# Graph attention with its block loop written out: log-adjacency as a matmul, first block's edge products built beside its tiles, next block's first tile inside the sums

**Trace summary.** The page is one execution under the profiler, slowest core; times in us unless marked ns, Lnnn a source line. Parts: engine busy times, 40 slices in busy tenths (PEclk is TensorE's granted clock), DMA queues, the critical chain, the costliest instruction groups (busy, mean ns, idle before and its releaser), DMA issues. The chain is left out here.

```text
span 3125.1 us, 41589 instructions
## 1 busy us (share of the span) xinstructions
PE 2441.4 (78%) x11798; PEld 1372.6 (44%) x11798; DVE 1664.2 (53%) x5210; ACT 1143.4 (37%) x2075; POOL 333.9 (11%) x383
## 2 busy tenths in 40 slices
PE   5663000397989953979797977989999999999997
PEld 3331000264534431454544536764444466654445
DVE  5667888654531167666565663224554454444346
ACT  2220000023312231454544545546654454443345
POOL 0000000010125001010101011002310110000000
PEclk9999999998999966989898988999999999999998
DMA  4000000001112001000000000000000000000003
GB/s 142 1 1 1 0 0 0 0 0 28 47 70 99 0 0 49 1 1 0 0 0 0 0 0 0 0 14 27 0 14 0 0 28 0 0 14 0 0 0 108
DMA packets 20235, 50.25 MB, mean 16 GB/s; under 512 B 3344, under 2 KB 12304, under 8 KB 17616
## 3 DMA queue, kind: packets, MB, share of 16 engines
q1 hardware_dynamic: 18064, 41.15, 3.8%
q0 software_dynamic: 2112, 8.39, 0.8%
HBM read 34.86 MB, written 14.68 MB: 16 GB/s over the span
## 5 line engine op out<-in xcount | busy, mean ns | idle before, releaser
L1815 PE MATMUL ps<-T,wx 128*128 x2832 | 624.9, 379 | 9.8 <-DMA wx<-in_l_wx 9.8
L1860 ACT ACTIVATE gate<-ps,lstm_bias,lstm_scale 128x512 f32<-128x512 f32 (+1 forms) x504 | 358.1, 723 | 428.9 <-PE ps L1826 356.5
L1815 PEld LDWEIGHTS ps<-T,wx 128*128 128x128 f16 (+1 forms) x2832 | 307.8, 109 | 320.9 <-issue 103.1
L1826 PE MATMUL ps<-state,wh 128*128 128x512 f16 (+1 forms) x1728 | 322.4, 346 | 0.0
L1826 PEld LDWEIGHTS ps<-state,wh 128*128 128x128 f16 x1728 | 168.9, 98 | 147.8
L1053 PE MATMUL ps<-T,l_w 128*128 (+1 forms) x512 | 224.9, 592 | 1.0 <-DVE l_hstat L1151 1.0
L1925 POOL COPY T<-state 128x512 f16 (+1 forms) x144 | 115.6, 865 | 861.9 <-DVE state L1909 861.9
L1894 DVE TENSOR_TENSOR gate<-gate 128x512 f32<-128x512 f32 (+1 forms) x72 | 44.0, 610 | 296.7 <-ACT gate L1860 288.6
L282 PE MATMUL ps<-tab,big 64*64 64x64 f32 x12 | 2.7, 324 | 247.9 <-DVE big L521 247.9
L1907 DVE SCALAR_TENSOR_TENSOR gate<-gate 128x512 f32<-128x512 f32 (+1 forms) x144 | 98.9, 687 | 127.3 <-ACT gate L1870 127.3
L1053 PEld LDWEIGHTS ps<-T,l_w 128*128 128x128 f32 x512 | 96.1, 190 | 116.6 <-issue 107.1
(11 more groups left out here) (429 smaller groups left out, 4171.0 us busy)
## 6 DMA issues: line engine op xcount, KB each, us to landing
X<-in_x POOLq DMA_DIRECT2D x4, 2048.0 KB, 21.7
out<-end_done SPq DMA_DIRECT2D x16, 512.0 KB, 2.9
split_raw<-in_l_split SPq DMA_DIRECT2D x16, 384.0 KB, 3.1
split_raw<-in_l_split SPq DMA_DIRECT2D x6, 1024.0 KB, 4.9
split<-split_halves SPq DMA_DIRECT2D x6, 1024.0 KB, 3.8
wx<-split SPq DMA_DIRECT2D x3, 1024.0 KB, 4.8
wh<-split SPq DMA_DIRECT2D x3, 1024.0 KB, 4.9
log_a<-in_adj_row SPq DMA_DIRECT2D x1, 2048.0 KB, 9.8
```

Of the source, the lines that this page charges most:

```text
L1815: mm = pe.matmul(bank, weight, x, start=k == 0 and a + b == 0, stop=t == 0 and k == 1 and (p == 1 or a == 1))
L1826: mm = pe.matmul(gate_bank(c, q), w_h[:, a, k, col:col + P], state[last][:, b, k, 0:C], start=False, stop=k == 1 and a == 1)
L1860: ins = nc.scalar.activation(gate[c][q][:, 0:C], ps[:, (c * 4 + q) * 512:(c * 4 + q) * 512 + C], ACT.Tanh if q == 2 else ACT.Sigmoid, bias ...
```

**Timings so far.**

| | before |
|---|---|
| median of three runs | 3128.14 us (3127.46 to 3129.56) |
| profiled execution, its time / span | 3126.89 / 3125.1 us |
| TensorE (PE) busy in the span | 2441.4 us, 78% |
| VectorE (DVE) / ScalarE (ACT) / GpSimd (POOL) busy | 1664.2 / 1143.4 / 333.9 us |
| mean granted TensorE clock | 0.955 |

**Task.**

```python
Xq = (H @ W_lin.T).reshape(bt, n, h, dh);  Xv = (H @ W_val.T).reshape(bt, n, h, dh)
e = einsum('behd,hd->beh', leaky_relu(Xq[:, src] + Xq[:, dst], 0.2), a)
e = e + log(A0[src, dst] + EPS)[None, :, None]
e_t = e.transpose(1, 0, 2)
ex = exp(e_t - segment_max(e_t, src)[src])
attn = ex / segment_sum(ex, src)[src]
Y = segment_sum(attn[..., None] * Xv[:, dst].transpose(1, 0, 2, 3), src)
out = Y @ W_out.T
x = layernorm(x + out)
```

**Modification.**

- The loop over the four blocks, and the loops over tiles inside it, are written out in Python; the copies of the tile to `xs` on GpSimd are gone, TensorE transposes `X` itself.
- The setup ahead of the first block keeps only the one-hot node rows, a 64 x 64 count and a 64 x 64 logarithm. `pairs` is made by VectorE in 16 quarter pieces, one behind each of the first block's 16 tiles; the per-edge counts follow every second tile from the ninth on. The logarithm is taken in the fifth tile, split into three bf16 parts and sent through HBM into three rows.
- Those rows are added by one more matmul with three partitions at the head of each dense product, so VectorE no longer adds the logarithm; the maximum and the subtraction read PSUM.
- Transposes of chunk k come one chunk later, and a fourth softmax buffer is there.
- The sums are eight products with 64 x 64 outputs on half of the partitions, straight from `value` and `attn`, in place of four with 128 x 128 outputs on staged copies: the staging on ScalarE (2 instructions for each tile) and on GpSimd is gone.
- The row statistics come one and two tiles behind the addition, without the copy.
- Within the sums of a block, the first tile of the next one is normalised, transposed, multiplied and split (`LEAD` = 9).

```diff
+    LEAD = BT - 7
+    PIECES = 4
-                sp.dma_start(log_a[:, :], io["adj_row"].broadcast_to([P, N * N])).then_inc(adj_in, 16)
+                sp.dma_start(log_a[:, :], io["adj"]).then_inc(adj_in, 16)
+                sp.wait_ge(log_parts_in, 1)
+                sp.dma_start(io["log_parts"].rearrange("j n m -> n j m"), log_part[:, :, :]).then_inc(log_kept, 16)
+                sp.wait_ge(log_kept, 16)
+                sp.dma_start(log_rows[:, :], io["log_parts"].rearrange("j n m -> j (n m)")).then_inc(log_rows_in, 16)
             @block.gpsimd
-                pair_edges(pool, EC - 1)
-                        pool.tensor_copy(xs[:, :], m.X[:, bass.ds(q * BT + t, 1), :]).then_inc(xs_in, 1)
-                            pool.tensor_copy(vs[s], value[:, bass.ds(i * 2 + s, 1), :]).then_inc(staged, 1)
             @block.tensor
-                for k in range(CHUNKS):
-                    for e in range(EC):
-                        mm = pe.matmul(bank(k), ones[:, :], pairs[:, e, k * 512:(k + 1) * 512],
-                                       start=e == 0, stop=e == EC - 1)
+                for e in range(EC):
+                    mm = pe.matmul(bank(2)[0:N, 0:N], at_node[:, 0, e, :], at_node[:, 1, e, :],
+                                   start=e == 0, stop=e == EC - 1)
+                def dense(v):
+                    k = v % CHUNKS
+                    if k > 1:
+                        pe.wait_ge(less_max, v - 1)
+                    pe.matmul(bank(k % 2), ones[0:3, :], log_rows[:, k * 512:(k + 1) * 512], start=True, stop=False)
+                    for j in range(3):
+                        for e in range(EC):
+                            mm = pe.matmul(bank(k % 2), part[j][:, e, :], pairs[:, e, k * 512:(k + 1) * 512],
+                                           start=False, stop=j == 2 and e == EC - 1)
+                def sums(u):
+                    t = u % BT
+                    if t > 1:
+                        pe.wait_ge(yt_in, (u - 1) * 2)
+                    for c in range(2):
+                        for h in range(2):
+                            for b in range(2):
+                                rows_b = slice(b * N, (b + 1) * N)
+                                mm = pe.matmul(bank(2 + 2 * b + t % 2)[h * N:(h + 1) * N, c * N:(c + 1) * N],
+                                               value[rows_b, t, (2 * c + h) * N:(2 * c + h + 1) * N],
+                                               attn[rows_b, c, t, h, :], start=True, stop=True)
                     for k in range(CHUNKS):
                         if k + 2 < CHUNKS:
-                            dense(k + 2)
-                        turn_weights(k)
+                            dense(q * CHUNKS + k + 2)
+                        if k:
+                            turn_weights(q * CHUNKS + k - 1)
+                    turn_weights(q * CHUNKS + CHUNKS - 1)
+                    sums(first)
+                    for t in range(1, BT):
+                        sums(first + t)
+                        output(first + t - 1)
+                        if q + 1 < BLOCKS:
+                            if t == LEAD:
+                                turn(after)
+                            if t == LEAD + 2:
+                                queries_values(after)
+                            if t == LEAD + 4:
+                                turn(after + 1)
+                    output(after - 1)
             @block.scalar
+                        if q == 0 and t == 4:
+                            act.wait_ge(odds_in, 1)
+                            nc.scalar.activation(log_a[:, :], log_a[:, :], ACT.Ln).then_inc(log_in, 1)
             @block.vector
-                        tt(x, bank(k % 2).rearrange("p (n m) -> p n m", m=N),
-                           log_a[:, k * 512:(k + 1) * 512].rearrange("p (n m) -> p n m", m=N), ALU.add)\
-                            .then_inc(dense_in, 1)
+                    link(total(top, dense_k, AX, largest))
+                    tt(x, dense_k, top[:, :, None].broadcast_to([P, NODES, N]), ALU.subtract).then_inc(less_max, 1)
+                    for t in range(BT):
+                        if t + 1 < BT:
+                            split_queries(first + t + 1)
+                        clip_sums(first + t)
+                        if q == 0:
+                            pair_edges(t // PIECES, t % PIECES)
+                            if t == 6:
+                                split_logs()
+                            if t > 7 and t % 2 == 0:
+                                count_same((t - 8) // 2)
+                    for t in range(BT + 2):
+                        u = first + t
+                        if t < BT:
+                            tt(X[:, u, :], bank(6 + t % 2)[:, 0:D], X[:, u, :], ALU.add).then_inc(added, 1)
+                        if 1 <= t <= BT:
+                            statistics(u - 1)
+                        if t > 1:
+                            aggregate(u - 2)
+                        if q + 1 < BLOCKS and t == LEAD + 3:
+                            split_queries(after)
```

More of the change, by code:

```diff
@@ L1261, in graph_attention @@
         by_row_in, by_edge_out = sem("l2_by_row_in"), sem("l2_by_edge_out")
[L1262 to L1275, removed]
+        parts_in, dense_out, less_max, exp_in, den_in, attn_in, turned2, w_in = (
+            sem(f"l2_{k}") for k in ("parts_in", "dense_out", "less_max", "exp_in", "den_in", "attn_in", "turned2",
+                                     "w_in"))
+        y_out, yt_in, o_out, added = (sem(f"l2_{k}") for k in ("y_out", "yt_in", "o_out", "added"))
+        step, turns = sem("l2_step"), sem("l2_turns")
         with nc.Block() as block:
@@ L1287, in _ @@
+                sp.dma_start(log_rows[:, :], io["log_parts"].rearrange("j n m -> j (n m)")).then_inc(log_rows_in, 16)
+                sp.wait_ge(log_rows_in, 16)
             @block.gpsimd
             def _(pool):
-                pool.wait_ge(nodes_in, 1)
-                pair_edges(pool, EC - 1)
[L1291 to L1295, removed]
-                        pool.tensor_copy(xs[:, :], m.X[:, bass.ds(q * BT + t, 1), :]).then_inc(xs_in, 1)
+                for q in range(BLOCKS):
@@ L1329, in _ @@
                 mm.then_inc(wa_out, 1)
[L1330 to L1336, removed]
-                        for c in range(2):
[L1338 to L1353, removed]
-                        for c in range(2):
[L1355 to L1376, removed]
@@ new lines, in queries_values @@
+                def queries_values(u):
+                    pe.wait_ge(xt_in, u + 1)
+                    for j in range(2):
+                        cols = slice(D, 2 * D) if j else slice(0, D + HEADS)
+                        for c in range(2):
+                            mm = pe.matmul(bank(0 if j else query_banks[u % 2])[:, cols], xt[:, c, :],
+                                           w["l2_wv"][:, c, :] if j else w["l2_wq"][:, c, :],
+                                           start=c == 0, stop=c == 1)
+                        mm.then_inc(v_out if j else q_out, 1)
@@ new lines, in gathers @@
+                def gathers(u):
+                    xq = xqs[u % 2]
+                    pe.wait_ge(xq_in, u + 1)
+                    for c in range(2):
+                        for j in range(3):
+                            for b in range(2):
+                                rows_b = slice(b * N, (b + 1) * N)
+                                mm = pe.matmul(bank(2 + 2 * b + c), xq[rows_b, j, c * P:(c + 1) * P],
+                                               gather[rows_b, :], start=j == 0, stop=j == 2)
+                                if j == 2:
+                                    mm.then_inc(gather_out, 1)
@@ new lines, in scores @@
+                def scores(u):
+                    pe.wait_ge(leaky_in, (u + 1) * 4)
+                    t = u % BT
+                    own = slice(2 * (BT - 1 - t), 2 * (BT - 1 - t) + 2 * BT)
+                    for b in range(2):
+                        for c in range(2):
+                            j = 2 * b + c
+                            mm = pe.matmul(bank(6)[j * 2 * BT:(j + 1) * 2 * BT, :], w["l2_a"][:, c, own],
+                                           leaky[j][:, :], start=t == 0, stop=False)
@@ new lines, in output @@
+                def output(u):
+                    t = u % BT
+                    pe.wait_ge(yt_in, (u + 1) * 2)
+                    if t > 1:
+                        pe.wait_ge(added, u - 1)
+                    for c in range(2):
+                        mm = pe.matmul(bank(6 + t % 2)[:, 0:D], yt[t % 2][:, c, :], w["l2_wo"][:, c, :],
+                                       start=c == 0, stop=c == 1)
+                    mm.then_inc(o_out, 1)
+                turn(0)
+                queries_values(0)
@@ L1377, in _ @@
+                turn(1)
+                pe.wait_ge(gather_in, 1)
+                for q in range(BLOCKS):
+                    first, after = q * BT, (q + 1) * BT
```

(151 more changed lines are left out.)

357 lines of the change are left out of this document (139 added, 218 removed).

**Effect.** The edit saved 3.8% of the run time.

The changed kernel takes 3007.96 us (median of four runs, 3007.13 to 3008.95) against 3127.8 us for the kernel before, also the median of four: a ratio of 0.9616 (95% interval 0.9599 to 0.9633), 120 us less. The profiled execution's span goes from 3125.1 to 3005.3 us.

The account below looks back on a forecast made before the run. Attention was taken as one chain limited by VectorE's setup, gapless TensorE tiles, the softmax round trip and per-tile handovers in the sums. Savings 33 + 38 + 31 = 102 us gave 3026 us; predicted 3028, between 2996 and 3062.

Parts of the forecast that it names:

- the start: Attention's first input transfer to first gather: without VectorE's setup the first gather comes near 1196 us, 47 us less.
- the softmax stages: First dense product to first sum: later transposes let TensorE run through, 33.5 us in place of 43.1; four blocks save 38.
- the sums with the hand-over to the next block: First sum to next gather: with one tile prepared inside, 37 us in place of 46.1; 27 us for three transitions.
- the last block's end: End of the last block's sums: about 4 us saved, counted with the three transitions in a term of 31 us.
- the give-back: First block: edge products and counts behind tiles where VectorE has little idle time return about 14 us, net 33 saved.
- The strongest way to end slower: Sums' sixteen short instructions run serially at old durations, 67 us back; written-out code and overfull VectorE 50 more: 3143 us.

**Why the prediction was right.**

The prediction was that the kernel becomes about 100 us faster, 3028 us, between 2996 and 3062. It takes 3007.96 us against 3127.8, 120 us less. The sum had four terms: the start (from the first input transfer to the first gather), with what the first block gives back; the softmax stages; the sums with the hand-over to the next block; and the last block's end. Three of them gained what it said or more, and the softmax gained less. That the total came within 20 us is partly luck: one term was 12 us too large, and the sums (21 us) and the give-back (6.5 us) erred the other way.

**Main cause.** In its setup and in its sums attention waited for VectorE, and both waits are gone. The largest part, 52 us, lies in the sums and hand-overs (from a block's first sum to the next block's first gather, three times, 137.2 to 95.2 us; the last block's end 46.0 to 35.6). Before, two limits lay there close together: VectorE's addition and linked row statistics at 2.05 us a tile, in a hardware loop, and TensorE's staged products at 1.76 us. The change lowers both, to VectorE's 1.0 us of work and TensorE's 1.45 us. With the staged sums put back alone the changed kernel took 30 us longer (a tile at 1.75 us), 21.9 us of it in these stages; with the linked statistics put back alone it took 11 us longer, 10.4 us in these stages, at 1.56 us a tile and not 2.05, since the loop stayed away. The other 20 us no run brought back: none had both limits at once, and none the loop. The second part is the start, 46.6 us less, of which the first block gives 7.5 back: with the edge products and counts ahead of the tiles again the kernel took 21 us longer. The third is the softmax, 25.9 us.

**The start, forecast 47 us, was right, and for its reason.** The step was that TensorE's first weight product waits for a setup it does not need, and that only the way from the product to the gather stays. The first gather came at 1195.2 us, forecast near 1196.

**The give-back in the first block, forecast 14 us, was 7.5: the size was off.** The step was that VectorE has little idle time behind the tiles. It has 1.2 us a tile, and a quarter piece takes 1.22 us: the first tiles still come every 4.70 us (1199.93 to 1204.63 us), so the sixteen pieces cost nothing there. What costs are the four counts of 2 us each, behind each of which TensorE waits 1.0 to 1.8 us; after the longest of these waits two products also ran at a lower clock. Timeline of TensorE there, in the changed kernel:

```profile
1263.44 1.06 PE L1348 MATMUL ps<-leaky,l_a 128*32 128x512 f32 x8 [1.17 <-DVE leaky L1581]
1264.44 1.47 PE L1336 MATMUL ps<-gather,l_xq 64*128 64x512 bf16 x12
1267.75 1.06 PE L1348 MATMUL ps<-leaky,l_a 128*32 128x512 f32 x8 [1.84 <-DVE leaky L1581]
1268.74 2.45 PE L1336 MATMUL ps<-gather,l_xq 64*128 64x512 bf16 x12
1272.11 1.94 PE L1348 MATMUL ps<-leaky,l_a 128*32 128x512 f32 x8 [0.92 <-DVE leaky L1581]
```

The same gathers take 1.47 us in one line and 2.45 in the other: the granted clock is 1.00, its level of 2.4 GHz, up to 1268.7 us, 0.56 in the mean of 1268.7 to 1272, and 0.50, its level of 1.2 GHz, from 1272 to 1275.

**The softmax, forecast 38 us, gained 25.9: the term was mis-sized by 12.** The step was 3.4 us for each of eight chunks and 7 us for the last chunk's way out, given as 33.5 us a block, though these figures add up to 34.2. A block took 36.3 us. The chunk was nearly right: 3.45 us in the middle, and 27.9 us for all eight (1281.6 to 1309.5) against 27.2. In that, the first dense product runs at half speed (4.74 us against 2.76, granted clock 0.50 from 1281.6 to 1284), right behind TensorE's wait of 4.15 us for the score parts; the next two chunks, without transposes, make up for most of it with 3.0 us. The way out was too short: from the last dense product to the first sum are 8.4 us (1309.5 to 1317.9) against 7. The three errors are 0.7, 0.7 and 1.4 us a block, 11 us over four. The mechanism, that later transposes take the round trip off TensorE, is half of it: with the transposes put back the kernel took 8 us longer, with VectorE's addition in place of the new matmul nothing (within the uncertainty of 5 us), with both 15 us. Either measure shortens the same way, dense product, VectorE, GpSimd, transpose, below TensorE's own time; only without both does it show in full. Both together are 13.1 us of the stages, and the staging of the first sums another 4.6; some 8 of the 25.9 us are not told apart (going back to three softmax buffers, or to the loop, was not tried).

**The sums and hand-overs, forecast 31 us, gained 52: the term was mis-sized by 21, and for a wrong reason.** The step was 37 us in place of 46.1 from a block's first sum to the next block's first gather, with one reason: the next block's first tile is prepared within the sums. The preparation saves nothing that the times show: without it the changed kernel took 3006.9 us against 3008.0. It moves work from behind the sums to between them: without it the three hand-overs are 2.7 us longer in sum and the softmax stages 2.0 us shorter. That VectorE and TensorE both become faster in each tile was no term of the sum. What shortened the hand-over, as the two traces show it, is that VectorE is no longer behind. Before, TensorE waited 2.47 us for the last addition and then ran the first products at half speed, with a granted clock of 0.50 from 1401.1 to 1409 us; after, it waits 0.52 us and the clock is 1.00 from 1345.1 to 1349.6. The kernel before at that place, on TensorE:

```profile
1401.15 2.10 PE L1346 MATMUL ps<-l_wq,l_xt 128*128 128x260 f32 x4 [2.47 <-DVE X L1685]
1403.05 1.91 PE L1346 MATMUL ps<-l_wv,l_xt 128*128 128x256 f32 x4
```

The same products take 1.14 and 1.03 us after the change. From the last output product to the next gather it was 14.1 us before, 4.5 after, and 8.2 with the linked statistics back and no early tile, in written-out code. So the writing-out of the loop seems to have a part of its own: with the very same statistics VectorE took 2.05 us a tile in the loop and 1.56 us without it, the difference being the gaps between the instructions, and 1.56 us is below the 1.76 us of the staged products, behind which VectorE would not have lagged. That part is argued from two traces; no run put the loop alone back, nor the staged sums and the linked statistics together.

**The strongest way to end slower was wrong in its first step.** It let the sixteen short instructions of a tile's sums run one behind the other, each as long as one of the eight before. They come far closer together: the output products start 0.39 us after the first of the sixteen, where eight instructions of 128 x 128 took 0.89. The Trainium skill, "TensorEngine Tiling (Array Packing)", section Tiling Modes, says that different tiles can load weights and multiply in parallel. The trace fits that without proving it: 16 instructions listed with 218 ns each, 3.5 us of single durations, stand in that step of 0.39 us; the eight before, on the whole array, overlap too, but less, 2.2 us (275 ns each) in 0.89.

**What to carry to other kernels.**

Where TensorE and a helper engine have nearly the same pace in a stage, look for the one that the other waits for, and price a change by what is left when both are lowered: here one limit put back alone cost 22 us and the other 10, of the 52 gained in these stages, and 20 came back with neither. Read the pace of a looped stage over whole turns, not over one instruction's neighbours, since the gaps at the loop's turn count. Work hidden behind a stage is free only up to that stage's idle time in each step: pieces of 1.22 us fitted 1.2 us of idle time and cost nothing, pieces of 2 us more did not.

**What the runs showed of the hardware.**

- VectorE's instructions in a hardware loop of two tiles had a gap of 0.60 us ahead of the first addition of a turn and 0.23 us ahead of the second; written out, with the same waits, 0.03 us. A tile took 2.05 us in the loop and 1.56 us without it. Which of the loop's own instructions cost this was not tried.
- One of the three `pairs` products on VectorE took 11.3 us, the others 4.4, while GpSimd's own product of the same kind, started 0.02 us earlier, took 7.0: 11.3 is 7.0 and 4.3, as if VectorE's work began only when GpSimd's had ended. The Trainium skill, "SBUF — State Buffer", section SBUF: two separate sides, describes the port pair that the two share as "an exclusive lock, not a bandwidth split", also for a VectorE operation with two inputs in SBUF against a GpSimd operation that reads SBUF, as here; the trace agrees.
- A matmul over 3 partitions and 512 columns costs 0.32 us of TensorE's time in a chunk (1299.72 to 1300.04 us), more than one over 128 partitions beside it (twelve in 2.6 us, 0.22 each): three partitions in place of 128 made it no cheaper.
